# Batch 0's projections inside the last attention steps, the last group's mask on TensorE, and batch 0's FFN beside batch 1's chain

## The chip, the cores and the metric

The kernel runs on the 8 NeuronCores of one Trainium2 chip. Each core works on its own 2 of the 16 batches, and nothing is exchanged between cores. The metric is the device time of the slowest core in microseconds. Five engines of a core matter here: TensorE (PE; PEld is its weight load), VectorE (DVE), ScalarE (ACT), GpSimd (POOL) and SyncE (SP), each with a queue of its own that runs strictly in order and waits on semaphores.

## The reference

For each batch of 256 rows of 256 numbers: a banded attention with 16 heads of 16 (a query sees the keys within 64 positions), a projection with bias and a residual, then a gated FFN of 768 hidden units with a second residual.

```python
x = x + _L0_xattn_ref(_layernorm(x), ctx, ctx, W_proj, b_proj)   # q = norm of x, k = v = ctx
x = x + _L0_ffn_ref(_layernorm(x), w_gate, w_up, w_down)

scores = jnp.einsum('bhqd,bhkd->bhqk', qh, kh) * scale
scores = jnp.where(dist > WINDOW, -jnp.inf, scores)              # WINDOW = 64
attn   = jax.nn.softmax(scores, axis=-1)
y      = jnp.einsum('bhqk,bhkd->bhqd', attn, vh)                 # heads joined again
return y @ W_proj.T + b_proj

gate, up = x @ wg.T, x @ wu.T                                    # weights are int / 127
return (jax.nn.silu(gate) * up) @ wd.T
```

## The kernel before, in words

A batch is two row tiles of 128, so a core has tiles 0 and 1 (batch 0) and 2 and 3 (batch 1). The 32 heads of a core are 8 groups of 4: groups 0 to 3 are batch 0, groups 4 to 7 batch 1. Nothing is scheduled by a tool: each engine's queue is written out by hand, and semaphores tie the queues together. PSUM's 8 banks are assigned by hand too (OUTER 0, INNER 1 and 2, STS 3 to 5, SUMS 6, TURN 7), and a wait often stands for a bank that must come free.

A group g goes through these steps.

- `turn_parts`, `stacking`: queries and keys in 16-bit parts are transposed on TensorE and copied out by VectorE.
- `scores` (L585): masked scores, only to find each row's maximum; `max_inner`, `max_outer` (L422, L418) reduce them on VectorE.
- `neg_turn` (L638), `neg_copy` (L427): the negated maxima are transposed and copied.
- `scoresT` (L650), two heads a call: the maxima (L664) and the transposed scores (L668) are summed in a bank of STS. Head n uses the bank of head n - 3, hence the wait for the exponential of head n - 3.
- `exps` (ScalarE, L309): one exponential for each head.
- `mask` (POOL, L258): sets the probabilities outside the band to zero, four instructions for a whole group, or twice four for the halves of group 7.
- `sum_heads` (TensorE, L685): probabilities times values, with the row sums, into SUMS; `heads_copy` (ScalarE, L313) takes them out.

Then, tile by tile: `heads_turn` (L700, four transposes), `divide` (VectorE, L436 and L438, gives y), `y_turn` (L708), `yT_copy` (VectorE for tiles 0 and 1, ScalarE for 2 and 3), `project` (L717), `residual1` with its statistics (VectorE, L444 and L446). Batch by batch: `spread2` (variance), `root2` (POOL, L267, the inverse root), `norm2` (VectorE, L392), `x2_turn` (L558), `x2_high` (ScalarE, L322) and `x2_low` (VectorE, L461).

The FFN is 13 units: `gate_up(n)` (L744, 8 matmuls), `silu` (ScalarE, L329), `hidden` (VectorE, L469), `hidden_high` (ScalarE, L334), `hidden_low` (POOL L283 in batch 0, VectorE L475 in batch 1), `down(n)` (L757, 4 matmuls). Units 0 to 5 are batch 0, units 6 to 12 batch 1 (the last two are halves).

TensorE's queue from the last attention steps on is in L777 to L820. ScalarE loads the table of Silu with a small activation at L355, between the last exponential and the copies of groups 6 and 7.

Of the kernel before, what the change touches and what calls it, by code (L numbers as in the profile page):

```python
# [15 lines left out]
P = 128  # L16
# [18 lines left out]
G = B * NG  # L35
BLK = WINDOW
BAND = P + WINDOW
VW = 32
# [10 lines left out]
GU_BANK = [STS[n % 3] if n < HT else (*STS, INNER, INNER + 1)[(n - HT) % 5] for n in range(NU)]  # L49
# [6 lines left out]
def build_program():  # L56
# [22 lines left out]
    with es:  # L79
# [66 lines left out]
        s_av, s_ho = sem("heads_summed"), sem("heads_copied")  # L146
        s_hT, s_inv, s_y, s_yT = sem("heads_transposed"), sem("sums_inverted"), sem("y_ready"), sem("y_transposed")
        s_yc = [sem(f"yT_copied{i}") for i in range(NT)]
# [35 lines left out]
        def bank_heads(i):  # L184
            return psum[:, (TURN, TURN, INNER, INNER + 1)[i], :]

        def bank_tile(i):
            return psum[:, INNER + i % QT, :]

        def bank_x2(b, u):  # L190
            return psum[:, ((OUTER, TURN), (OUTER, SUMS))[b][u], :]
# [4 lines left out]
        def bank_down(i):  # L196
            return (psum[:, TURN, 0:D], psum[:, TURN, D:2 * D], psum[:, SUMS, 0:D], psum[:, OUTER, 0:D])[i]

        with nc.Block() as block:
# [15 lines left out]
            def _(pool):  # L215
# [72 lines left out]
            def _(act):  # L288
# [22 lines left out]
                def heads_copy(g):  # L311
                    act.wait_ge(s_av, g + 1)
                    nc.scalar.activation(heads[:, g], psum[:, SUMS, 0:T], ACT.Copy).then_inc(s_ho, 1)  # L313

                def yT_copy(i):
                    act.wait_ge(s_yT, i + 1)
                    nc.scalar.activation(yT[:, i], bank_tile(i)[:, 0:D].rearrange("p (u q) -> p u q", u=DT), ACT.Copy).then_inc(s_yc[i], 1)
# [58 lines left out]
            def _(dve):  # L376
# [56 lines left out]

                def divide(i):
# [42 lines left out]
                def yT_copy(i):  # L477
                    dve.wait_ge(s_yT, i + 1)
                    nc.vector.tensor_copy(yT[:, i], bank_tile(i)[:, 0:D].rearrange("p (u q) -> p u q", u=DT)).then_inc(s_yc[i], 1)
# [30 lines left out]
                for g in range(1, G):  # L510
# [42 lines left out]
            def _(pe):  # L553
# [95 lines left out]

                def scoresT(g, j):  # L650
                    b, p0 = group(g)
                    n = GROUP * g + 2 * j
                    if g == 0 and j == 0:
# [6 lines left out]
                    for q in range(QT):  # L660
                        for c in range(2):
                            if q == 0 and n + c >= 3:
                                pe.wait_ge(s_P, n + c - 2)
                            mm(bank_st(n + c)[:, q * BAND:(q + 1) * BAND], pick[rows(c), j], negT[rows(c), g % 2, q * WINDOW:q * WINDOW + BAND],  # L664
                               start=q == 0, stop=False, skip_group_check=True)
# [7 lines left out]
                def sum_heads(g):  # L673
# [6 lines left out]
                    if g >= 1:  # L680
                        pe.wait_ge(s_ho, g)
                    pe.wait_ge(s_mk, 4 * (g + 1) if g < G - 1 else 4 * g + 8)
                    for q in range(QT):
                        for r in range(GROUP):
                            last = mm(psum[VW * r:VW * (r + 1), SUMS, q * WINDOW:q * WINDOW + BAND], vals[:, b * QT + q, h0 + r, :],  # L685
# [4 lines left out]
                def heads_turn(i):  # L690
                    b, q = divmod(i, QT)
                    pe.wait_ge(s_ho, NG * (b + 1))
# [4 lines left out]
                    else:  # L697
                        pe.wait_ge(s_x1, QT)
# [4 lines left out]
                def y_turn(i):  # L703
                    pe.wait_ge(s_y, i + 1)
                    if i == 0:
                        pe.wait_ge(s_mB, G)
                    for u in range(DT):
                        last = nc.tensor.transpose(bank_tile(i)[:, u * P:(u + 1) * P],  # L708
# [3 lines left out]
                def project(i):  # L712
                    pe.wait_ge(s_yc[i], 1)
                    if i == 0:
                        pe.wait_ge(ld_wp, 16)
                    for u in range(DT):
                        last = mm(bank_tile(i)[:, 0:D], yT[:, i, u, :], wpT[:, u, :], start=u == 0, stop=u == DT - 1)  # L717
                    last.then_inc(s_pr, 1)

                def x2_turn(b):  # L720
                    pe.wait_ge(s_xn2, (b + 1) * QT)
                    if b == 0:
                        pe.wait_ge(s_nc, G)
                        pe.wait_ge(s_y, QT)
                    else:
                        pe.wait_ge(s_xl, b * DT)
                        pe.wait_ge(s_ho, G)
# [3 lines left out]
                def gate_up(n):  # L731
                    b, j, lo, hi = UNITS[n]
                    if n == 0:
                        pe.wait_ge(ld_w[0], 32)
                        pe.wait_ge(ld_w[1], 32)
                        pe.wait_ge(s_P, B * HEADS)
# [32 lines left out]
                for k in range(G):  # L769
# [7 lines left out]
                    if k == G - 1:  # L777
                        heads_turn(1)
# [77 lines left out]
```

## Time and profile before

| | |
|---|---|
| time, median of 3 runs | 81.84 us (81.59 to 82.47) |
| time of the profiled execution | 82.15 us |
| its span, core 3, the slowest | 80.6 us |
| spans of cores 0 to 7 | 79.5, 79.7, 77.7, 80.6, 78.0, 77.0, 78.3, 78.6 us |
| mean granted TensorE clock of cores 0 to 7 | 0.978, 0.979, 1.000, 0.956, 0.971, 1.000, 0.947, 0.975 |
| busy on core 3: PE, PEld, DVE, ACT, POOL | 64.0, 46.5, 46.6, 36.7, 33.0 us |
| chain that ended last, by engine | PE 58%, issue 10%, DVE 9%, ACT 7%, DMA 7%, POOL 4% |

The profiled execution took 1.55 us more than the span of its slowest core (82.15 against 80.6). Times below are from the start of a core's span, and of core 3 where no other is named. The granted clock is a share of 2.4 GHz: 1.00 is 2.4 GHz and 0.50 is 1.2 GHz. A stretch of TensorE that the timeline shows with an "x4" or "x8" counts the records; a matmul of 32-bit data leaves two. Matmuls overlap, so the step from one start to the next is what one costs in a row of them, and the duration is longer.

### The profile page before, as it was taken

To read this page: it belongs to the slowest core of one execution; us is meant where nothing else is said; L and a number is where in the kernel's file an instruction comes from. 1 tells how busy PE (TensorE), PEld (TensorE's weight loads), DVE (VectorE), ACT (ScalarE), POOL (GpSimd) and SP (SyncE) were. 2 spreads that over 40 slices of the span, in tenths; PEclk is the share of its full clock that TensorE was granted. 3 is DMA by queue.
4 is the path that set the end of the run, shared out by engine and by line. 5 is a ranking of instruction groups with operands and counts; after the bars stand their busy time and mean duration, and the time that the engine had idled before them with its cause. 6 is when DMAs were issued, how large, how long until landed. Compare 5 with 4: busy or idle time off the path is not lost.

```text
span 80.6 us, 2662 instructions; the slowest of 8 cores (77.0 to 80.6 us)
## 1 busy us (share of the span) xinstructions
PE 64.0 (79%) x944; PEld 46.5 (58%) x944; DVE 46.6 (58%) x112; ACT 36.7 (45%) x87; POOL 33.0 (41%) x69
## 2 busy tenths in 40 slices
PE   0998459968799999998979794379949975999950
PEld 0998239745465556656545472347828834989710
DVE  0826877598976767674962055662144674158860
ACT  3305829146546464656278841023161353166610
POOL 4700596000859999854636953000033627000000
PEclk9999995699999999999999999965999999999999
DMA  0797079000025527170000000000000000002103
GB/s 0 141 291 255 28 90 106 8 4 8 0 11 95 73 37 77 25 92 13 0 8 0 0 0 0 0 0 8 0 0 0 0 0 4 8 0 82 48 0 130
DMA packets 2316, 3.31 MB, mean 41 GB/s; under 512 B 256, under 2 KB 1664, under 8 KB 2304
## 3 DMA queue, kind: packets, MB, share of 16 engines
q0 software_dynamic: 864, 1.18, 12.1%
q1 hardware_dynamic: 1440, 1.97, 8.0%
q8 instruction: 8, 0.13, 0.6%
q14 instruction: 4, 0.03, 0.1%
HBM read 3.80 MB, written 0.52 MB: 54 GB/s over the span
## 4 chain that ended last, share of the span: by engine, by line
PE 58%; issue 10%; DVE 9%; ACT 7%; DMA 7%; POOL 4%; SPq 0%; DVEq 0%; ACTq 0%; POOLq 0%
PE psum L744 15%; DMA ctxs<-ctx 7%; PE psum L685 6%; PE psum L580 6%; PE psum L757 5%; PE psum L717 4%; PE psum L664 3%; PE psum L614 2%; PE psum L620 2%; POOL probs L258 2%; PE psum L668 2%; PE psum L601 2%; PE psum L647 2%; DVE stack L413 2%; PE psum L700 2%
## 5 line engine op out<-in xcount | busy, mean ns | idle before, releaser
L258 POOL TENSOR_SCALAR_AFFINE_SELECT probs<-probs 128x256 f32<-128x256 f32 (+2 forms) x36 | 16.1, 482 | 13.1 <-ACT probs L309 13.1
L309 ACT ACTIVATE probs<-psum 128x384 f32<-128x384 f32 x32 | 14.0, 488 | 8.7 <-PE psum L668 8.5
L329 ACT ACTIVATE gs<-psum 128x256 f32<-128x256 f32 (+1 forms) x13 | 4.7, 364 | 11.5 <-PE psum L744 11.3
L424 DVE TENSOR_REDUCE neg<-psum 128x4 f32<-128x768 f32 x8 | 7.6, 956 | 2.6 <-PE psum L621 2.6
L469 DVE SCALAR_TENSOR_TENSOR hf<-psum,gs 128x256 f32<-128x256 f32 (+1 forms) x13 | 5.1, 399 | 6.1 <-ACT gs L329 6.1
L764 PE MATMUL psum<-ident 128*128 128x128 f32 x40 | 6.9, 346 | 2.2 <-POOL ident L219 2.2
L283 POOL TENSOR_TENSOR hl<-hf,hh 128x256 f16<-128x256 f32 x6 | 3.9, 667 | 11.4 <-ACT hh L334 11.4
L764 PEld LDWEIGHTS psum<-ident 128*128 128x128 f32 x40 | 6.5, 255 | 2.3 <-issue 2.3
L685 PE MATMUL psum<-probs,vals 128*32 128x192 f32 x128 | 6.9, 330 | 1.0 <-POOL probs L258 0.5
L757 PE MATMUL psum<-wdT,hh 128*128 128x256 f16 x24 | 5.9, 271 | 1.8 <-POOL hl L283 1.3
L744 PE MATMUL psum<-xh,wgT 128*128 128x256 f16 (+1 forms) x26 | 6.7, 285 | 0.5 <-DVE xl L461 0.5
L744 PE MATMUL psum<-xl,wgT 128*128 128x256 f16 (+1 forms) x26 | 6.7, 286 | 0.0
L413 DVE COPY stack<-psum 128x1024 f16<-128x1024 f16 x7 | 4.8, 690 | 3.0 <-PE psum L580 2.9
L744 PE MATMUL psum<-xh,wuT 128*128 128x256 f16 (+1 forms) x26 | 6.5, 279 | 0.0
L664 PE MATMUL psum<-negT,pick 64*128 64x192 f16 x64 | 5.8, 247 | 0.8 <-ACT probs L309 0.5
L744 PE MATMUL psum<-xl,wuT 128*128 128x256 f16 (+1 forms) x26 | 6.4, 275 | 0.0
L313 ACT ACTIVATE heads<-psum 128x256 f32<-128x256 f32 x8 | 3.0, 381 | 7.2 <-PE psum L685 7.2
L334 ACT ACTIVATE hh<-hf 128x256 f16<-128x256 f32 (+1 forms) x13 | 5.1, 398 | 2.6 <-DVE hf L469 2.6
L757 PE MATMUL psum<-wdT,hl 128*128 128x256 f16 x24 | 5.9, 272 | 0.0
L444 DVE TENSOR_TENSOR X<-psum,X 128x256 f32<-128x256 f32 x4 | 1.7, 422 | 6.8 <-PE psum L717 6.8
L420 DVE TENSOR_REDUCE neg<-psum 128x4 f32<-128x512 f32 x8 | 5.5, 681 | 0.0
L668 PE MATMUL psum<-stack 64*128 64x192 f16 x64 | 5.4, 242 | 0.0
(90 smaller groups left out, 150.3 us busy)
## 6 DMA issues: line engine op xcount, KB each, us to landing
X<-x SPq DMA_DIRECT2D x2, 256.0 KB, 5.0
ctxs<-ctx SPq DMA_DIRECT2D x2, 256.0 KB, 5.8
out<-yo SPq DMA_DIRECT2D x4, 128.0 KB, 1.9
wgT<-wg POOLq DMA_DIRECT2D x2, 192.0 KB, 4.6
wuT<-wu POOLq DMA_DIRECT2D x2, 192.0 KB, 3.3
wdT<-wd POOLq DMA_DIRECT2D x2, 192.0 KB, 4.3
wpT<-wp SPq DMA_DIRECT2D x1, 256.0 KB, 6.1
bias_all<-bias SPq DMA_DIRECT2D x1, 128.0 KB, 6.0
```

Of the source, the lines that this page charges most:

```text
L258: nc.gpsimd.affine_select(out=p, in_=p, compare_op=ALU.is_ge, fill=0.0, base=base, pattern=[[0, size], [step, n]], channel_multiplier=cm). ...
L309: nc.scalar.activation(probs[:, n], bank_st(n)[:, 0:2 * BAND], ACT.Exp, scale=DH ** -0.5).then_inc(s_P, 1)
L334: nc.scalar.activation(hh[:, b, j, lo:hi], hf[:, n % GU_BUF, lo:hi], ACT.Copy).then_inc(s_hh, 1)
L413: nc.vector.tensor_copy(stack[:, g].rearrange("p s j t -> p (s j t)"), bank_turn(g)).then_inc(s_stack, 1)
L420: nc.vector.tensor_reduce(max_into(g, 0), bank_outer.rearrange("p (c j k) -> p c j k", c=2, j=2), AX_X, ALU.max, negate=True).then_inc(s_m ...
L424: nc.vector.tensor_reduce(max_into(g, 1), psum[:, INNER:INNER + 2, 0:2 * BAND].rearrange("p c (j k) -> p c j k", j=2), AX_X, ALU.max, nega ...
L664: mm(bank_st(n + c)[:, q * BAND:(q + 1) * BAND], pick[rows(c), j], negT[rows(c), g % 2, q * WINDOW:q * WINDOW + BAND], start=q == 0, stop= ...
L668: last = mm(bank_st(n + c)[:, q * BAND:(q + 1) * BAND], k_of(g, c, j)[:, q * P:(q + 1) * P], q_of(g, c, j)[:, q * WINDOW:q * WINDOW + BAND ...
L685: last = mm(psum[VW * r:VW * (r + 1), SUMS, q * WINDOW:q * WINDOW + BAND], vals[:, b * QT + q, h0 + r, :], probs[:, GROUP * g + r, q * BAN ...
L744: last = mm(bank_gu(n)[:, half * T + lo:half * T + hi], w[:, u, j * P:(j + 1) * P], part[:, b, u, lo:hi], start=u == 0 and v == 0, stop=u ...
L757: last = mm(bank_down(b * QT + q), part[:, b, j, q * P:(q + 1) * P], wdT[:, j, :], start=j == 0 and v == 0 and (b == 1 or q == 0), stop=j ...
L764: mm(psum[:, SUMS, 0:P], ident[:], ident[:], start=True, stop=True)
```

## The change

The attention up to group 5's maxima is as before, but that POOL adds the bias of one tile after each of the groups 0 to 3 (before: two tiles after group 1 and two after group 2). What changes:

1. `heads_turn(1)` goes ahead of `scores(7)`; `divide(1)` goes ahead of group 7's maxima on VectorE. Both `y_turn`s of batch 0 follow `scores(7)` and write one bank (TURN), and one VectorE copy of 512 columns replaces two copies of 256.
2. `project(0)` stands between the two halves of group 7's `scoresT`, and `project(1)` behind the second half, ahead of `sum_heads(6)`. The results go to OUTER and INNER.
3. Group 7 is masked by TensorE: `masksT` adds -1e30 outside the band before the exponential, two matmuls for each head. POOL's eight instructions for group 7 are gone, and `sum_heads(7)` waits for the exponentials alone. Group 6 is now masked in two halves.
4. Group 7's sums have a bank of their own (INNER + 1). Group 6's are copied by VectorE, behind batch 0's `spread2`; ScalarE copies only group 7's.
5. `heads_turn(3)` goes ahead of `x2_turn(0)`. `y_turn(2)` goes ahead of `gate_up(0)`, `y_turn(3)` and `project(2)` ahead of `gate_up(1)`, and `project(3)` ahead of `gate_up(2)`. ScalarE's copies of y for tiles 2 and 3 stand ahead of and behind `silu(0)`; before they stood behind `silu(0)` and `hidden_high(0)`.
6. The 13 units take turns in five banks from the start, where batch 0's had three; `x2_high(1)` stands behind `hidden_high(4)`.

**TensorE, from group 7's scoresT to its sums.** L708 is `y_turn`, L664 and L668 are `scoresT`, L685 is `sum_heads`, L717 is `project`; before, from `y_turn(1)` on:

```order
L708 MATMUL psum<-ident,y 128x128 [waits y_ready]
L708 MATMUL psum<-ident,y 128x128
L664 MATMUL psum<-negT,pick 128x192 [waits probs] x2
L664 MATMUL psum<-negT,pick 128x192 x2
L668 MATMUL psum<-stack 128x192 x4
L685 MATMUL psum<-probs,vals 32x192 [waits neg_copied,heads_copied,probs_masked]
L685 MATMUL psum<-probs,vals 32x192 x7
L717 MATMUL psum<-wpT,yT 128x256 [waits yT_copied0,proj_loaded]
L717 MATMUL psum<-wpT,yT 128x256
L717 MATMUL psum<-wpT,yT 128x256 [waits yT_copied1]
L717 MATMUL psum<-wpT,yT 128x256
L685 MATMUL psum<-probs,vals 32x192 [waits neg_copied,heads_copied,probs_masked]
```

Now, from behind group 6's `scoresT` on (L661 is `masksT`, L702 `sum_heads`, L678 and L682 `scoresT`, L741 `project`):

```order
L661 MATMUL psum<-masks,ident_b 128x192 [waits probs]
L661 MATMUL psum<-masks,ident_b 128x192
L661 MATMUL psum<-masks,ident_b 128x192 [waits probs]
L661 MATMUL psum<-masks,ident_b 128x192
L702 MATMUL psum<-probs,vals 32x192 [waits neg_copied,heads_copied,probs_masked]
L702 MATMUL psum<-probs,vals 32x192 x7
L678 MATMUL psum<-negT,pick 128x192 [waits neg_copied]
L678 MATMUL psum<-negT,pick 128x192 x3
L682 MATMUL psum<-stack 128x192 x4
L741 MATMUL psum<-wpT,yT 128x256 [waits yT0_yT1_copied,proj_loaded,max_outer,max_inner]
L741 MATMUL psum<-wpT,yT 128x256
L661 MATMUL psum<-masks,ident_b 128x192 [waits probs]
```

Four mask matmuls now stand ahead of `sum_heads(5)`, the second pair behind a wait for an exponential of group 6, and `project(0)` comes before the second half of `scoresT` and not behind `sum_heads(6)`.

**TensorE, from batch 1's heads to the first unit of the FFN.** L700 and L721 are `heads_turn`, L558 and L563 are `x2_turn`, L727 is `y_turn`, L744 and L767 are `gate_up`. Before:

```order
L700 MATMUL psum<-ident,heads 128x128 [waits heads_copied,x1_ready]
L700 MATMUL psum<-ident,heads 128x128 x3
L558 MATMUL psum<-ident,xn 128x128 [waits normed2,neg_copied,y_ready]
L558 MATMUL psum<-ident,xn 128x128 x3
L700 MATMUL psum<-ident,heads 128x128 [waits heads_copied,x1_ready]
L700 MATMUL psum<-ident,heads 128x128 x3
L744 MATMUL psum<-xh,wgT 128x256 [waits w_gate_loaded,w_up_loaded,probs,x2_low]
```

Now:

```order
L721 MATMUL psum<-ident,heads 128x128 [waits group6_copied,group7_copied,probs]
L721 MATMUL psum<-ident,heads 128x128 x3
L721 MATMUL psum<-ident,heads 128x128 [waits group6_copied,group7_copied,probs]
L721 MATMUL psum<-ident,heads 128x128 x3
L563 MATMUL psum<-ident,xn 128x128 [waits normed2,yT0_yT1_copied]
L563 MATMUL psum<-ident,xn 128x128 x3
L727 MATMUL psum<-ident,y 128x128 [waits y_ready]
L727 MATMUL psum<-ident,y 128x128
L767 MATMUL psum<-xh,wgT 128x256 [waits w_gate_loaded,w_up_loaded,x2_low]
```

Both `heads_turn`s of batch 1 are now ahead of `x2_turn(0)`, and `y_turn(2)` ahead of the first unit.

**ScalarE, the first units of the FFN.** `gs` is `silu`, `hh` is `hidden_high`, `yT` is `yT_copy`. Before, from `silu(0)` on:

```order
L329 ACTIVATE gs<-psum 128x256 [waits gate_up]
L317 ACTIVATE yT<-psum 128x256 [waits y_transposed]
L329 ACTIVATE gs<-psum 128x256 [waits gate_up] x2
L334 ACTIVATE hh<-hf 128x256 [waits hidden]
L317 ACTIVATE yT<-psum 128x256 [waits y_transposed]
L334 ACTIVATE hh<-hf 128x256 [waits hidden]
```

Now, from `yT_copy(2)` on:

```order
L322 ACTIVATE yT<-psum 128x256 [waits y_transposed]
L334 ACTIVATE gs<-psum 128x256 [waits gate_up]
L322 ACTIVATE yT<-psum 128x256 [waits y_transposed]
L334 ACTIVATE gs<-psum 128x256 [waits gate_up]
L339 ACTIVATE hh<-hf 128x256 [waits hidden]
L334 ACTIVATE gs<-psum 128x256 [waits gate_up]
L339 ACTIVATE hh<-hf 128x256 [waits hidden]
```

`yT_copy(3)` no longer stands behind `silu(2)` and `hidden_high(0)`, but right behind `silu(0)`.

The diff, cut to its core:

```diff
+LAST = GROUP * (G - 1)
...
-GU_BANK = [STS[n % 3] if n < HT else (*STS, INNER, INNER + 1)[(n - HT) % 5] for n in range(NU)]
+GU_BANK = [(INNER, INNER + 1, OUTER, *STS[0:2])[n % 5] for n in range(NU)]
...
 # POOL
-                    mask(g, GROUP)
+                    mask(g, GROUP if g < G - 2 else 2)
                     if g < 4:
                         weights(1 + g // 2, g % 2)
-                    if g in (1, 2):
-                        pool.wait_ge(s_xn1, NT)
-                        pool.wait_ge(ld_bias, 16)
-                        add_bias(2 * (g - 1))
-                        add_bias(2 * (g - 1) + 1)
-                mask(G - 1, 2)
+                        if g == 0:
+                            pool.wait_ge(s_xn1, NT)
+                            pool.wait_ge(ld_bias, 16)
+                        add_bias(g)
...
 # ScalarE
                 nc.scalar.activation(warm[:], eps[:], ACT.Silu)
-                heads_copy(G - 2)
                 heads_copy(G - 1)
                 x2_high(0)
+                yT_copy(2)
                 for n in range(NU):
                     silu(n)
                     if n == 0:
-                        yT_copy(2)
-                    if n == 2:
-                        hidden_high(0)
                         yT_copy(3)
+                    if 1 <= n < NU - 1 and n != HT:
+                        hidden_high(n - 1)
                     if n == HT - 1:
                         x2_high(1)
-                    if 2 <= n < NU - 1 and n != HT:
-                        hidden_high(n - 1)
-                    if n == HT - 1:
                         hidden_high(n)
...
 # VectorE
+                def heads_copy():
+                    dve.wait_ge(s_av, G - 1)
+                    nc.vector.tensor_copy(heads[:, G - 2], psum[:, bank_sums(G - 2), 0:T]).then_inc(s_ho6, 1)
...
                     if g == G - 2:
                         divide(0)
-                    if g == G - 1:
+                    neg_copy(g)
+                    if g == G - 2:
                         divide(1)
-                    neg_copy(g)
-                yT_copy(0)
-                yT_copy(1)
+                yT_copy()
                 residual1(0)
                 residual1(1)
                 spread2(0)
+                heads_copy()
                 norm2(0)
...
 # TensorE
+                def masksT(n):
+                    pe.wait_ge(s_P, n - 2)
+                    band = masks.rearrange("p m k -> p (m k)")
+                    for q in range(QT):
+                        lo = (QT - 1 - q) * WINDOW
+                        mm(bank_st(n)[:, q * BAND:(q + 1) * BAND], ident_b[:], band[:, lo:lo + BAND], start=q == 0, stop=False, skip_group_check=True)
...
                     if k == G - 1:
-                        heads_turn(1)
+                        y_turn(0)
+                        y_turn(1)
                     if k >= 3:
                         sum_heads(k - 3)
                     scoresT(k - 1, 0)
...
                     neg_turn(k)
-                    if k == G - 1:
-                        y_turn(0)
                     scoresT(k - 1, 1)
+                    if k == G - 2:
+                        heads_turn(1)
+                masksT(LAST)
+                masksT(LAST + 1)
                 sum_heads(G - 3)
                 scoresT(G - 1, 0)
-                y_turn(1)
+                project(0)
+                masksT(LAST + 2)
+                masksT(LAST + 3)
                 scoresT(G - 1, 1)
+                project(1)
                 sum_heads(G - 2)
-                project(0)
-                project(1)
                 sum_heads(G - 1)
                 heads_turn(2)
+                heads_turn(3)
                 x2_turn(0)
-                heads_turn(3)
+                y_turn(2)
                 gate_up(0)
-                y_turn(2)
-                gate_up(1)
                 y_turn(3)
                 project(2)
+                gate_up(1)
+                project(3)
                 gate_up(2)
-                project(3)
```

## Rows read from the trace of the kernel before

**Rows 1.** The page, span in 40 slices: granted TensorE clock in tenths.
```profile
PEclk9999995699999999999999999965999999999999
```

**Rows 2.** The chain of waits, core 3: start us, us, what.
```profile
43.03 1.41 POOL probs L258 x3
...
47.23 0.43 DVE X L444
...
67.11 0.68 POOL hl L283
```

**Rows 3.** Timeline, TensorE, 37 to 46 us: start, duration, line, operation [idle before].
```profile
41.43 0.34 PE L664 MATMUL psum<-negT,pick 64*128 64x192 f16 x4
...
42.13 0.86 PE L685 MATMUL psum<-probs,vals 128*32 128x192 f32 x16 [0.19 <-issue]
42.92 0.34 PE L664 MATMUL psum<-negT,pick 64*128 64x192 f16 x4
...
44.15 0.32 PE L664 MATMUL psum<-negT,pick 64*128 64x192 f16 x3 [0.17 <-ACT probs L309]
```

**Rows 4.** Timeline, VectorE, 36 to 70 us.
```profile
37.70 0.42 DVE L438 TENSOR_TENSOR y<-psum,inv 128x256 f32<-128x256 f32 x1
...
38.61 0.96 DVE L424 TENSOR_REDUCE neg<-psum 128x4 f32<-128x768 f32 x1 [0.17 <-PE psum L621]
...
50.58 0.74 DVE L392 TENSOR_SCALAR xn<-X,mv,rstd 128x256 f32<-128x256 f32 x2 [0.97 <-POOL rstd L267]
...
63.80 1.21 DVE L392 TENSOR_SCALAR xn<-X,mv,rstd 128x256 f32<-128x256 f32 x2 [0.59 <-POOL rstd L267]
```

**Rows 5.** Timeline, ScalarE, 42 to 47 us.
```profile
42.03 0.87 ACT L309 ACTIVATE probs<-psum 128x384 f32<-128x384 f32 x2 [0.42 <-PE psum L668]
...
45.56 1.28 ACT L355 ACT_TABLE_LOAD   x1
46.86 0.20 ACT L355 ACTIVATE warm<-eps 128x1 f32<-128x1 f32 x1
```

**Rows 6.** Timeline, GpSimd, 34 to 41 us.
```profile
35.15 1.95 POOL L258 TENSOR_SCALAR_AFFINE_SELECT probs<-probs 128x256 f32<-128x256 f32 x4 [1.20 <-ACT probs L309]
```

**Rows 7.** Timeline, TensorE, 45.5 to 69 us.
```profile
45.92 1.99 PE L717 MATMUL psum<-wpT,yT 128*128 128x256 f32 x8
...
49.47 0.63 PE L700 MATMUL psum<-ident,heads 128*128 128x128 f32 x4 [0.77 <-ACT heads L313]
...
53.27 0.37 PE L744 MATMUL psum<-xh,wgT 128*128 128x256 f16 x1 [0.50 <-DVE xl L461]
...
56.96 1.03 PE L717 MATMUL psum<-wpT,yT 128*128 128x256 f32 x4
...
60.06 1.10 PE L717 MATMUL psum<-wpT,yT 128*128 128x256 f32 x4 [1.20 <-ACT yT L317]
...
65.36 0.63 PE L558 MATMUL psum<-ident,xn 128*128 128x128 f32 x4
...
68.36 0.27 PE L744 MATMUL psum<-xh,wgT 128*128 128x256 f16 x1
```

**Rows 8.** Busy us by engine, granted clock (PEclk), 49 to 57 us, two cores.
```profile
core 3: us, PE busy (x) PEld busy (x) DVE busy (x) ACT busy (x) POOL busy (x), PEclk, DMA share, GB/s
49.00:57.00 8.00, 5.42 (x33) 4.10 (x34) 3.57 (x13) 1.64 (x6) 0.71 (x1) 0.79 0.01 2
...
core 5: us, PE busy (x) PEld busy (x) DVE busy (x) ACT busy (x) POOL busy (x), PEclk, DMA share, GB/s
49.00:57.00 8.00, 5.83 (x43) 4.74 (x44) 3.60 (x11) 2.97 (x9) 0.85 (x2) 1.00 0.01 2
```

**Rows 9.** Timeline, TensorE, core 5.
```profile
51.03 0.27 PE L744 MATMUL psum<-xh,wgT 128*128 128x256 f16 x1 [0.50 <-DVE xl L461]
...
61.73 0.63 PE L558 MATMUL psum<-ident,xn 128*128 128x128 f32 x4
```

**Rows 10.** Timeline, TensorE, core 0.
```profile
43.88 0.86 PE L685 MATMUL psum<-probs,vals 128*32 128x192 f32 x16 [0.49 <-POOL probs L258]
```

More of the change, by code:

```diff
@@ L184, in bank_heads, with bank_y, bank_project, bank_sums @@
         def bank_heads(i):
[L185 to L188 removed]
+            return psum[:, (TURN, TURN, SUMS, STS[2])[i], :]
+        def bank_y(i):
+            return (psum[:, TURN, 0:D], psum[:, TURN, D:2 * D], psum[:, SUMS, 0:D], psum[:, STS[2], 0:D])[i]
+        def bank_project(i):
+            return psum[:, (OUTER, INNER, SUMS, STS[2])[i], 0:D]
         def bank_x2(b, u):
[L191 removed]
+            return psum[:, ((OUTER, TURN), (SUMS, STS[2]))[b][u], :]
+        def bank_sums(g):
+            return SUMS if g < G - 1 else INNER + 1
         def bank_gu(n):
@@ L661, in scoresT @@
                         for c in range(2):
-                            if q == 0 and n + c >= 3:
+                            if q == 0 and n + c >= 3 and not masked:
                                 pe.wait_ge(s_P, n + c - 2)
                             mm(bank_st(n + c)[:, q * BAND:(q + 1) * BAND], pick[rows(c), j], negT[rows(c), g % 2, q * WINDOW:q * WINDOW + BAND],
-                               start=q == 0, stop=False, skip_group_check=True)
+                               start=q == 0 and not masked, stop=False, skip_group_check=True)
                     for q in range(QT):
@@ L679, in sum_heads @@
                         pe.wait_ge(s_vals, b + 1)
-                    if g >= 1:
-                        pe.wait_ge(s_ho, g)
-                    pe.wait_ge(s_mk, 4 * (g + 1) if g < G - 1 else 4 * g + 8)
+                    if g < G - 1:
+                        if g >= 1:
+                            pe.wait_ge(s_ho, g)
+                        pe.wait_ge(s_mk, 4 * (g + 1) if g < G - 2 else 4 * g + 8)
+                    else:
+                        pe.wait_ge(s_P, B * HEADS)
                     for q in range(QT):
                         for r in range(GROUP):
-                            last = mm(psum[VW * r:VW * (r + 1), SUMS, q * WINDOW:q * WINDOW + BAND], vals[:, b * QT + q, h0 + r, :],
+                            last = mm(psum[VW * r:VW * (r + 1), bank_sums(g), q * WINDOW:q * WINDOW + BAND], vals[:, b * QT + q, h0 + r, :],
                                       probs[:, GROUP * g + r, q * BAND:(q + 1) * BAND],
@@ L691, in heads_turn @@
                     b, q = divmod(i, QT)
-                    pe.wait_ge(s_ho, NG * (b + 1))
+                    if b == 0:
+                        pe.wait_ge(s_ho, NG)
+                    else:
+                        pe.wait_ge(s_ho6, 1)
+                        pe.wait_ge(s_ho7, 1)
                     if i == 0:
@@ L703, in y_turn @@
                 def y_turn(i):
-                    pe.wait_ge(s_y, i + 1)
-                    if i == 0:
-                        pe.wait_ge(s_mB, G)
+                    pe.wait_ge(s_y, max(i + 1, QT))
                     for u in range(DT):
-                        last = nc.tensor.transpose(bank_tile(i)[:, u * P:(u + 1) * P],
+                        last = nc.tensor.transpose(bank_y(i)[:, u * P:(u + 1) * P],
                                                    y[:, i].rearrange("p h d -> p (h d)")[:, u * P:(u + 1) * P], ident[:])
@@ L712, in project @@
                 def project(i):
-                    pe.wait_ge(s_yc[i], 1)
+                    if i < QT:
+                        pe.wait_ge(s_yc0, 1)
+                    else:
+                        pe.wait_ge(s_yc[i], 1)
                     if i == 0:
                         pe.wait_ge(ld_wp, 16)
+                        pe.wait_ge(s_mA, G)
+                        pe.wait_ge(s_mB, G)
                     for u in range(DT):
-                        last = mm(bank_tile(i)[:, 0:D], yT[:, i, u, :], wpT[:, u, :], start=u == 0, stop=u == DT - 1)
+                        last = mm(bank_project(i), yT[:, i, u, :], wpT[:, u, :], start=u == 0, stop=u == DT - 1)
                     last.then_inc(s_pr, 1)
@@ L735, in gate_up @@
                         pe.wait_ge(ld_w[1], 32)
+                    if n == 1:
+                        pe.wait_ge(s_ho7, 1)
+                    if n == 3:
                         pe.wait_ge(s_P, B * HEADS)
```

27 lines of the change are left out of this document (12 added, 15 removed).

## The prediction, made before the changed kernel was timed

> **What bounds the kernel now.** I read the granted clock first. It has two dips on core 3 [rows 1]: one at 12 to 16 us and one near 53 to 57. The view by core puts the second one's mean over 49 to 57 us at 0.79, against 1.00 on core 5 [rows 8]; of the eight cores six read 0.79 and two 1.00. So the slowest core has two stretches at 1.2 GHz, and the second lies under the FFN's first units.
>
> Then the chain of waits [rows 2]. Around 43 to 50 us it goes through POOL's mask of group 6, both projections, and the residual of tile 0. TensorE is the engine released, not the one that bounds. The timeline of TensorE shows what follows [rows 7]: both projections from 45.92 us, `heads_turn(2)` at 49.47, the first `gate_up` only at 53.27 (behind norm, turn and split), `project(3)` at 60.06 after 1.20 us of idling for a copy on ScalarE, `x2_turn(1)` at 65.36, and `gate_up(6)`, the first of batch 1, at 68.36. From there the span's last 12.24 us (80.6 less 68.36) are nearly dense. Before `gate_up(6)` stand two waits: VectorE's `norm2(1)`, held until 63.80 [rows 4], and POOL's low parts at 67.11 [rows 2]. So two serial chains bound the middle, batch 0's up to 53.27 and batch 1's up to 68.36. The question is when each ends.
>
> **The change, part by part**, on core 3's clock.
>
> *Bias on POOL.* Four additions are spread over four groups. No group gets more than one more than before in front of its mask, about 0.7 us, and POOL waited 1.20 us for the exponentials ahead of group 4's mask [rows 6]. Cost 0; without that cover it would be at most 0.7 once.
>
> *`heads_turn(1)` early.* It needs y of tile 0, ready at 38.12 [rows 4], so it runs from 38.3 to 38.9 (0.63 for four transposes [rows 7]). `scores(7)`, which started at 37.8, waits behind it until 38.85. On VectorE `divide(1)` (reciprocal, then 0.42, together 0.8) now stands ahead of group 7's maxima: these start at 39.7 and not at 38.61 [rows 4]. The negated maxima, and with them the second half of group 6's `scoresT`, are late by 0.9: 42.3 for 41.43 [rows 3].
>
> *Masks on TensorE.* The trace has no such matmul. Four of 192 columns span 0.34 us, tail included [rows 3]. A pair costs between nothing (inside a wait) and 0.34; I take 0.17, since half of the row's 0.34 is tail; in sum 0.7 of work. Dearer is the wait. `masksT` of the second head needs the third exponential of group 6. These exponentials begin 0.6 after the scores (42.03 for 41.43 [rows 3, 5]), thus at 42.9, and the first of the two is done at 43.4. Queued behind is `sum_heads(5)`: 43.75 for 42.13 [rows 3], 1.6 late. `scoresT` of group 7 starts at 44.5 for 42.92. Then come `project(0)` (about 1.0, half of 1.99 [rows 7]) and two more masks, and the second half of `scoresT` starts at 46.2 for 44.15 [rows 3]: 2.05 late. The last exponential ends at 47.7 for 45.54.
>
> *What this buys.* POOL's masks are gone from the end: two halves of a group, after which `sum_heads(7)` could not run ahead. Now the order is `project(1)` at 46.5, `sum_heads(6)` at 47.5, `sum_heads(7)` at 48.3 (0.79 a step, 42.13 to 42.92 [rows 3]), done at 49.15. ScalarE loads its table from 47.7 to 49.0 and warms it until 49.2 (1.28 and 0.20 [rows 5]), so the load ends together with the sums and the copy of group 7 follows at 49.3. `heads_turn(2)` starts at 49.9 for 49.47, 0.4 late, and `heads_turn(3)` is done at 50.9, under the norm.
>
> In this trace the instruction behind the table load starts 0.02 us after it [rows 5]. The Trainium skill ("ScalarE: Activation LUTs", section What ACT_TABLE_LOAD costs) adds a drain of about 1.38 us to a load of 1.28. By that the copy would come 1.4 later and `x2_turn(0)`, now queued behind both `heads_turn`s, about 0.8 later. The trace agrees with the load and not with the drain, so the sum has none.
>
> *Batch 0's chain.* Before, the residual of tile 0 came 1.31 behind the start of the projections (47.23 less 45.92 [rows 2, 7]) and that of tile 1 0.87 later, at 48.10. Now the later one is bound by `project(1)`: 46.5 and 1.3 are 47.8. From there the steps are the same (VectorE's copy of group 6, 0.42, fits into the 0.97 that it waited for POOL [rows 4]). So the norm goes from 50.58 to 50.3 and `gate_up(0)` from 53.27 to 53.0. **Gain 0.3.** Bounds: nothing, if the table load or a clock dip makes `heads_turn(3)` late, and 1.2, if `masksT` costs no wait.
>
> *Batch 1's chain.* `y_turn(2)` lies in front of `gate_up(0)`, inside the wait for the low part. With a full clock a `gate_up` is 8 steps of 0.11, 0.87. y of tile 3 is ready at 53.9, so: `gate_up(0)` to 53.9, `project(2)` to 55.2, `gate_up(1)` to 56.1, `project(3)` to 57.0. Its input is copied right behind `silu(0)`, by 54.9. Before, it started at 60.06 [rows 7]. The residual and its statistics run at 57.3, the variance is done at 59.0; POOL is busy with the second low part until 59.7 and does the root by 60.4 (0.68 an instruction [rows 2]); `norm2(1)` starts at 60.5 for 63.80. It still holds `hidden(3)` behind it, until 61.25.
>
> TensorE meanwhile: six `gate_up`, two projections, three `down` (0.44 each), in all 8.5 from 53.0 and about 0.3 of waits: `x2_turn(1)` at 61.85 for 65.36. The parts of unit 3 and 4 then come one behind the other as before (0.41 high, 0.68 low): `down(3)` at 63.1, `down(4)` at 63.75, `gate_up(6)` at 64.2 for 68.36. The tail is the same code with the same five banks.
>
> **The sum.** 68.36 less 64.2 is 4.15. Of it 0.3 is batch 0's chain. The clock is the second term: from `gate_up(0)` to `x2_turn(1)` core 3 needs 12.09 (65.36 less 53.27 [rows 7]) and core 5, at the full clock, 10.70 [rows 9], so **1.4** is the dip. The rest, **2.45**, is batch 1's chain that starts earlier. The span becomes 76.45, the profiled time 78.0 (1.55 lies around the span). The median of the runs before is 0.3 below the profiled one, so the forecast is **77.7 us**, a ratio of 0.95.
>
> Whether the dip goes is a choice. It came after the lull between `sum_heads(7)` and `gate_up(0)`: 48.70 to 53.27, in which TensorE did three sets of four transposes. The new lull is 49.15 to 53.0 and holds those three and `y_turn(2)`. Cores 2 and 5 passed the old lull without a dip, so it stands near the edge, and the new one is 0.7 shorter and fuller.
>
> **The rivals.**
>
> 1. *The dip stays under the first units.* For it: six of eight cores had it, and one is enough, since the slowest decides. Against it: the shorter lull. The stretch is full of matmuls now, so it costs at least the same 1.4: 79.1. The Trainium skill ("TensorE: Matmul & The Clock Gate", section Part 4: PE-mode transpose) says that transposes do not count as work for the clock in the way matmuls do; the lull is filled with transposes only, so by that rule the dip stays. The trace is open on it: two cores of eight kept 1.00 through the same transposes. Chance 0.28.
> 2. *Batch 1's chain is not the end of the middle.* If POOL's low parts or `norm2(1)` ahead of `hidden(3)` keep TensorE waiting as long as now (66 to 68 us on the old clock), the 2.45 stays away: 77.7 and 2.45 are 80.2. For it: POOL does the root behind a low part in both. Against: its inputs are 3 us earlier. Chance 0.10.
> 3. *Slower: the clock falls inside attention.* The new waits of TensorE (0.4 before `scores(7)`, 0.3 and 0.9 around the first masks) make a dip there. A dip under dense work cost core 3 1.25: group 6's sums start at 45.13 there and at 43.88 on core 0 [rows 10], which had no early dip. With 1.4 each, three more dips make 81.9 and no change, four make 83.3. It decides from the third on. Against it: no core dips between 20 and 49 us, where such waits recur. Chance 0.04.
> 4. *Nothing gained:* the late `scoresT` and the lull swallow both chains (waits between engines of 0.3 more on each of the dozen handovers): about 81.6. Chance 0.05.
>
> The forecast itself has 0.53.
>
> **Range and chances.** Low end: on the core that decides the early dip may be missing (1.25), 76.45, rounded 76.3. High end: rival 2, 80.2. What a measurement can tell from no change here is about 1%, that is 81.0 to 82.7. Forecast and rivals 1 and 2 lie below; of rival 3 half is slower. With a margin for terms that I sized by neighbours: faster 0.91, same 0.05, slower 0.04.
>
> **What would show each step.** In the changed kernel's profile: `heads_turn(1)` ahead of `scores(7)` and group 7's maxima about 1.1 later; a wait of TensorE for an exponential ahead of a mask, 0.5 or more; mask matmuls with a step of 0.08; `heads_turn(2)` near 49.9 and the copy of group 7 right behind the table load; `gate_up(0)` near 53.0; the granted clock of 50 to 57 us at 1.00 on most cores; `project(3)` at 56 to 57 with no wait for ScalarE; `gate_up(6)` 4 us earlier on core 3, 2.8 on core 5; 12.2 us from there to the end. Wrong would make me: a clock of 0.5 under the first units on every core, or `x2_turn(1)` waiting for `norm2(1)`.

## The result, and the profile after

The changed kernel takes **77.8 us** (median of 4 runs, 77.62 to 78.93) against 82.16 us for the kernel before, timed beside it. The ratio is 0.948, interval 0.939 to 0.957. The forecast was 77.7, the range 76.3 to 80.2. The profiled execution took 77.68 us, and the span of its slowest core, now core 4, is 76.1 us.

The page of the profile after (its head, busy time by engine, and the granted clock in 40 slices):

```profile
span 76.1 us, 2669 instructions; the slowest of 8 cores (74.5 to 76.1 us)
...
PE 62.2 (82%) x952; PEld 45.5 (60%) x952; DVE 46.7 (61%) x112; ACT 36.3 (48%) x86; POOL 31.3 (41%) x65
...
PEclk9999999999999999999999999999999999999999
```

Both dips of [rows 1] are gone from the slowest core. The view of 49 to 57 us reads 1.00 on all eight cores, where six read 0.79 before [rows 8]. Core 4's row, with its busy us by engine ahead of the clock:

```profile
49.00:57.00 8.00, 6.42 (x45) 4.97 (x46) 5.00 (x15) 2.70 (x8) 0.97 (x2) 1.00 0.01 2
```

TensorE's timeline on core 4, from the start of batch 0's heads to `gate_up(6)` (start, duration, line, operation, idle before):

```profile
35.77 0.63 PE L721 MATMUL psum<-ident,heads 128*128 128x128 f32 x4 [0.31 <-ACT heads L318]
...
37.44 0.63 PE L721 MATMUL psum<-ident,heads 128*128 128x128 f32 x4 [0.39 <-DVE y L443]
...
42.12 0.34 PE L661 MATMUL psum<-masks,ident_b 128*128 128x192 bf16 x2
42.85 0.33 PE L661 MATMUL psum<-masks,ident_b 128*128 128x192 bf16 x2 [0.40 <-ACT probs L314]
43.24 0.86 PE L702 MATMUL psum<-probs,vals 128*32 128x192 f32 x16
...
45.43 0.49 PE L661 MATMUL psum<-masks,ident_b 128*128 128x192 bf16 x4
45.86 0.34 PE L678 MATMUL psum<-negT,pick 64*128 64x192 f16 x4
...
46.29 1.13 PE L741 MATMUL psum<-wpT,yT 128*128 128x256 f32 x4
47.35 1.51 PE L702 MATMUL psum<-probs,vals 128*32 128x192 f32 x32
49.84 1.06 PE L721 MATMUL psum<-ident,heads 128*128 128x128 f32 x8 [0.98 <-DVE heads L437]
...
52.64 0.27 PE L767 MATMUL psum<-xh,wgT 128*128 128x256 f16 x1 [0.56 <-DVE xl L466]
...
55.65 1.03 PE L741 MATMUL psum<-wpT,yT 128*128 128x256 f32 x4
...
61.32 0.60 PE L563 MATMUL psum<-ident,xn 128*128 128x128 f32 x4
62.71 0.27 PE L780 MATMUL psum<-wdT,hh 128*128 128x256 f16 x1 [0.79 <-POOL hl L288]
...
63.77 0.27 PE L767 MATMUL psum<-xh,wgT 128*128 128x256 f16 x1
```

`project(3)`, ahead of which TensorE idled 1.20 us for ScalarE at 60.06 [rows 7], starts at 55.65 with no wait. A wait for POOL's low part of unit 3 remains ahead of `down(3)` (0.79), and a new one for an exponential stands ahead of the second mask (0.40). Before, a second wait for POOL, for the low part of unit 4, stood ahead of `down(4)` on core 3, the row below; now 0.2 are left between the two (`down(3)` and `down(4)` start at 62.71 and 63.34, and four matmuls take 0.44):

```profile
67.92 0.27 PE L757 MATMUL psum<-wdT,hh 128*128 128x256 f16 x1 [0.53 <-POOL hl L283]
```

The absolute times of two executions can't be laid side by side, since a core reaches its first `heads_turn` anywhere from 34.1 to 36.8 us over all kernels here, though nothing ahead of it differs but where POOL adds the bias. So I use three distances, read from TensorE's timeline: A, from the first `heads_turn` to `gate_up(0)`; B, from there to `gate_up(6)`; C, from there to the end of the span. Wherever the clock is full, A and B repeat from core to core, mostly within 0.05 us and at most 0.2. C does not: it goes from 12.15 to 12.97 over all kernels. Its first part does repeat (TensorE's last matmul ends 9.51 or 9.52 behind `gate_up(6)` on every core of the kernel before and of the changed one); what varies is mostly the end, in which the last result is sent out.

| kernel, core | first heads_turn | A | B | C | span |
|---|---|---|---|---|---|
| before, core 3 (slowest) | 36.60 | 16.67 | 15.09 | 12.24 | 80.6 |
| before, core 5 (full clock) | 34.34 | 16.69 | 13.70 | 12.27 | 77.0 |
| after, core 4 (slowest) | 35.77 | 16.87 | 11.13 | 12.33 | 76.1 |

The difference of the two slowest cores is 0.83 earlier at the first `heads_turn`, 0.20 more in A, 1.39 less in B by the clock (15.09 on core 3 to 13.70 on core 5), 2.57 less in B by the order (13.70 to 11.13) and 0.09 more in C: in sum 4.5, and 80.6 less 76.1 is 4.5.

### The profile page after: what moved, and what is told of

It reads as the page before. It is cut to its first block, busy times and chain, and to the rows that moved or that the text cites. A ratio compares the mean times of both kernels' runs of the same rounds, so it can differ in the third digit from the quotient of the medians.

```text
span 76.1 us, 2669 instructions; the slowest of 8 cores (74.5 to 76.1 us)
## 1 busy us (share of the span) xinstructions
PE 62.2 (82%) x952; PEld 45.5 (60%) x952; DVE 46.7 (61%) x112; ACT 36.3 (48%) x86; POOL 31.3 (41%) x65
## 4 chain that ended last, share of the span: by engine, by line
PE 59%; DVE 12%; issue 10%; ACT 7%; DMA 6%; POOL 1%; DVEq 0%; ACTq 0%; POOLq 0%
PE psum L767 13%; PE psum L702 7%; DMA X<-x 6%; PE psum L780 5%; PE psum L741 5%; PE psum L678 5%; PE psum L585 4%; PE psum L721 3%; PE psum L619 3%; PE psum L682 3%; PE psum L625 2%; PE psum L606 2%; PE psum L652 2%; DVE xn L393 1%; DVE mv L389 1%
## 5 line engine op out<-in xcount | busy, mean ns | idle before, releaser
L265 POOL TENSOR_SCALAR_AFFINE_SELECT probs<-probs 128x256 f32<-128x256 f32 (+2 forms) x32 | 14.2, 481 | 12.2 <-ACT probs L314 12.2
L702 PE MATMUL psum<-probs,vals 128*32 128x192 f32 x128 | 6.7, 330 | 0.4
L678 PE MATMUL psum<-negT,pick 64*128 64x192 f16 x64 | 5.7, 247 | 1.2 <-DVE negT L430 0.9
L767 PE MATMUL psum<-xh,wgT 128*128 128x256 f16 (+1 forms) x26 | 6.1, 264 | 0.6 <-DVE xl L466 0.6
L767 PE MATMUL psum<-xl,wgT 128*128 128x256 f16 (+1 forms) x26 | 6.1, 264 | 0.0
L767 PE MATMUL psum<-xl,wuT 128*128 128x256 f16 (+1 forms) x26 | 6.1, 265 | 0.0
L767 PE MATMUL psum<-xh,wuT 128*128 128x256 f16 (+1 forms) x26 | 6.1, 264 | 0.0
L682 PE MATMUL psum<-stack 64*128 64x192 f16 x64 | 5.4, 243 | 0.0
L678 PEld LDWEIGHTS psum<-negT,pick 64*128 64x128 f16 x64 | 2.1, 94 | 5.0 <-issue 4.9
```

Source lines behind the costliest of these rows:

```text
L265: nc.gpsimd.affine_select(out=p, in_=p, compare_op=ALU.is_ge, fill=0.0, base=base, pattern=[[0, size], [step, n]], channel_multiplier=cm). ...
L682: last = mm(bank_st(n + c)[:, q * BAND:(q + 1) * BAND], k_of(g, c, j)[:, q * P:(q + 1) * P], q_of(g, c, j)[:, q * WINDOW:q * WINDOW + BAND ...
L702: last = mm(psum[VW * r:VW * (r + 1), bank_sums(g), q * WINDOW:q * WINDOW + BAND], vals[:, b * QT + q, h0 + r, :], probs[:, GROUP * g + r, ...
L767: last = mm(bank_gu(n)[:, half * T + lo:half * T + hi], w[:, u, j * P:(j + 1) * P], part[:, b, u, lo:hi], start=u == 0 and v == 0, stop=u ...
```

## The experiments

Ten kernels were made, and the changed one was timed once more as a yardstick. All were run in three groups, each beside the kernel before (medians 82.3, 81.55 and 82.49). Where a kernel is within 1% of another I go by A and B. They are given for cores at the full clock:

| kernel | A | B | median us | ratio to before, interval |
|---|---|---|---|---|
| before | 16.67 | 13.70 | | |
| changed, timed again | 16.87 | 11.13 | 77.74 | 0.954 (0.941 to 0.967) |
| e1 FFN order only | 16.67 | 11.21 | 79.07 | 0.963 (0.949 to 0.976) |
| e2 attention part only | 16.87 | 13.70 | 81.15 | 0.990 (0.980 to 0.999) |
| e3 changed, POOL masks | 16.00 to 16.17 | 11.12 to 11.22 | 76.96 | 0.946 (0.940 to 0.953) |
| e4 before, lull filled with matmuls | 16.64 | 13.70 | 80.50 | 0.981 (0.971 to 0.992) |
| e5 before, lull filled with transposes | 16.64 | 13.70 | 80.65 | 0.983 (0.973 to 0.992) |
| e6 changed, mask behind sums | 16.34 | 11.13 | 77.97 | 0.959 (0.951 to 0.967) |
| e7 changed, norm behind hidden(3) | 16.87 | 10.58 | 77.71 | 0.957 (0.949 to 0.964) |
| e8 both | 16.35 | 10.58 | 76.64 | 0.945 (0.942 to 0.948) |
| e9 e3 and norm behind hidden(3) | 16.00 to 16.18 | 10.58 to 10.68 | 76.34 | 0.942 (0.925 to 0.959) |
| e10 e9 and x2_turn(1) earlier | 16.00 to 16.18 | 11.3 | 76.99 | 0.947 (0.937 to 0.957) |

**e1 and e2: each half of the change alone.** e1 is the kernel before with the FFN's order of the change on TensorE and ScalarE, banks untouched:

```diff
+                y_turn(2)
                 gate_up(0)
-                y_turn(2)
-                gate_up(1)
                 y_turn(3)
                 project(2)
+                gate_up(1)
+                project(3)
                 gate_up(2)
-                project(3)
```

with ScalarE's `yT_copy(2)` ahead of `silu(0)` and `yT_copy(3)` behind it, `hidden_high(0)` behind `silu(1)`, and `x2_high(1)` behind `hidden_high(4)`. e2 is the changed kernel with these lines and ScalarE's order as before.

> The kernel before with only the new order of the FFN's first units (y_turn, project and ScalarE's copies of tiles 2 and 3 ahead of the units, as in the change; banks, attention and masks as before). Theory (the gain is batch 1's chain, which starts earlier): from the first gate_up to gate_up(6) 11.1 to 11.6 us on a core at the full clock, where the kernel before has 13.7 and the change 11.13; gate_up(0) stays where it was, 16.7 behind heads_turn(0); time about 79.6 to 80.0, and most cores still with the clock dip. Rival (the attention part carries the gain): 81.3 or more.

> The changed kernel with the FFN's first units in the order of before (y_turn(2) behind gate_up(0), project(2) behind gate_up(1), project(3) behind gate_up(2), ScalarE's copies as before). Theory: from gate_up(0) to gate_up(6) about 13.7 us at the full clock, as before; gate_up(0) 16.9 behind heads_turn(0); no clock dip on most cores; time about 80.5 to 81. Rival (the attention part carries the gain): below 79.5.

e1: B is 11.2 on the five cores at the full clock, A is 16.67, and three of eight cores still show 0.79 over 49 to 57 us, fewer than the "most" that were expected. Its 79.07 is 0.5 below what was expected. e2: B 13.70 on all eight cores and A 16.87; all eight read 1.00; 81.15, a little above what was expected. The theory holds: the 2.5 us of B belong to the FFN's order alone, TensorE's and ScalarE's together. The attention part gives nothing in A (it costs 0.20), and what it brings to the time is the clock.

**e4 and e5: the lull filled.** In the kernel before (the extra results are written to a free bank and never used; e5 has `nc.tensor.transpose` of `ident`, 12 and 4 of them, in place of the matmuls):

```diff
                 heads_turn(2)
+                warm_up(6)
                 x2_turn(0)
                 heads_turn(3)
+                warm_up(2)
```

> The kernel before with idle TensorE time filled: 6 matmuls of ident by ident (128 columns, 32-bit, result unused) behind heads_turn(2) and 2 more ahead of gate_up(0). Theory (the dip costs 1.4 and comes from the lull): the granted clock of 49 to 57 us is 1.00 on all cores, time about 80.7. Rival (the dip is bound to place or power and not to the lull): six of eight cores keep it, 82.2.

> As the filled kernel, but the lull is filled with 12 and 4 transposes of ident (128x128, 32-bit) in place of the matmuls, about the same TensorE time. If transposes hold the clock as matmuls do: no dip, time about 80.7. If they do not count: the dip stays on most cores, 82.2.

Granted clock over 49 to 57 us, first core 3 of the filled kernel with matmuls (e4), then core 6 of the one with transposes (e5). In both kernels all eight cores read 1.00, and B is 13.70 on all sixteen.

```profile
49.00:57.00 8.00, 7.17 (x57) 6.28 (x58) 3.83 (x14) 1.98 (x6) 0.71 (x1) 1.00 0.01 2
```

```profile
49.00:57.00 8.00, 7.16 (x58) 5.84 (x56) 4.18 (x12) 2.10 (x7) 0.54 (x1) 1.00 0.01 2
```

So the dip comes from the lull, and work in it, of no use otherwise, is worth about 1.7 us to the kernel before (80.50 and 80.65 against 82.3). Sixteen transposes kept the clock up as eight matmuls did.

The lull of the kernel before holds twelve transposes in 4.6 us, with idle time between them. The fall to 1.2 GHz does not wait for its end on every core. On cores 0 and 1 it comes up to 0.3 behind the start of `gate_up(0)`, on cores 3 and 7 0.3 and 0.6 ahead of it, but on core 4 already at 49.5 and on core 6 at 49.6, when of the twelve only `heads_turn(2)`'s four had run. Core 4's `x2_turn(0)` shows it, with 1.09 for four transposes that take 0.63 at the full clock:

```profile
49.58 1.09 PE L558 MATMUL psum<-ident,xn 128*128 128x128 f32 x4 [1.58 <-DVE xn L392]
```

Such a core pays less in B (14.31 and 14.07, for 15.09 on core 3), since part of its dip lies in the lull. e2 adds that a shorter lull is enough: the same twelve transposes between the end of `sum_heads(7)` and `gate_up(0)`, in 3.8 us and not 4.6, left all eight cores at 1.00.

**e3: group 7's mask on POOL again.** The first line is POOL's, the others are TensorE's; the waits that go with them (`scoresT` of group 7 for the exponentials, `sum_heads(7)` for the mask) are left out here.

```diff
+                mask(G - 1, 2)
                 pool.wait_ge(s_half, 1)
                 root2(0)
...
-                masksT(LAST)
-                masksT(LAST + 1)
                 sum_heads(G - 3)
                 scoresT(G - 1, 0)
                 project(0)
-                masksT(LAST + 2)
-                masksT(LAST + 3)
                 scoresT(G - 1, 1)
```

> The changed kernel with group 7 masked by POOL again (two halves of four instructions, as before) and no mask matmuls; all else as changed. Theory (the masks are not on the path, the chain of batch 0 runs over project(1)): the waits of TensorE for exponentials ahead of the masks go (0.4) and the mask matmuls too (0.3 or more), so project(1) is 0.5 earlier; sum_heads(7) waits for POOL until about 12.9 behind heads_turn(0) and the heads_turns behind it end about when x2_turn(0) could start; gate_up(0) 16.5 to 17.0 behind heads_turn(0), time within 0.3 of the change (77.5 to 78.1). Rival (the mask on TensorE is what lets the end of attention run): gate_up(0) 17.7 or more behind, time 78.6 or more.

TensorE's timeline on core 7 of it, whose first `heads_turn` is at 35.65 (L703 is `sum_heads`, L742 `project`, L564 `x2_turn`, L768 `gate_up`), then POOL's, and then VectorE's `norm2(0)`, first here and then in the changed kernel (core 4):

```profile
42.49 0.86 PE L703 MATMUL psum<-probs,vals 128*32 128x192 f32 x16 [0.24 <-POOL probs L265]
...
45.21 1.13 PE L742 MATMUL psum<-wpT,yT 128*128 128x256 f32 x4
...
47.78 0.86 PE L703 MATMUL psum<-probs,vals 128*32 128x192 f32 x16 [0.65 <-POOL probs L265]
...
50.28 0.60 PE L564 MATMUL psum<-ident,xn 128*128 128x128 f32 x4
...
51.82 0.27 PE L768 MATMUL psum<-xh,wgT 128*128 128x256 f16 x1 [0.36 <-DVE xl L467]
```

```profile
44.88 1.25 POOL L265 TENSOR_SCALAR_AFFINE_SELECT probs<-probs 128x128 f32<-128x128 f32 x4 [0.29 <-ACT probs L315]
46.38 1.25 POOL L265 TENSOR_SCALAR_AFFINE_SELECT probs<-probs 128x128 f32<-128x128 f32 x4 [0.24 <-ACT probs L315]
```

```profile
49.00 0.74 DVE L394 TENSOR_SCALAR xn<-X,mv,rstd 128x256 f32<-128x256 f32 x2 [0.61 <-POOL rstd L274]
```

```profile
50.09 0.74 DVE L393 TENSOR_SCALAR xn<-X,mv,rstd 128x256 f32<-128x256 f32 x2 [0.61 <-POOL rstd L274]
```

`project(1)` is 9.56 behind the first `heads_turn` and not 10.52 (46.29 less 35.77), and A is 0.7 to 0.9 shorter than the change's. `sum_heads(7)` does wait 0.65 for POOL, but most of that wait lies beside batch 0's residual, root and norm. `x2_turn(0)`, behind both `heads_turn`s, starts 1.28 behind `norm2(0)` where the change has 0.99, so at most 0.3 of it counts. So both were off: theory said no difference within 0.3, rival said slower, and the mask on TensorE is a loss of 0.7 to 0.9. Without it the attention part is worth 0.5 to 0.7 in A against the kernel before (16.67). That this comes from the projections, which no longer stand behind group 6's sums, is my reading; no run moved them alone. The mask eats the gain and 0.2 more.

**e6, e7, e8: two waits of the change removed.** e6 puts `masksT(LAST + 1)` behind `sum_heads(G - 3)`. e7 is one figure on VectorE:

```diff
-                    if n == 2:
+                    if n == 3:
                         norm2(1)
```

> The changed kernel with the second masksT behind sum_heads(5) and not ahead of it. Theory (its wait of 0.4 for an exponential delays all that follows): group 7's scoresT, project(1) and gate_up(0) come 0.3 to 0.4 earlier, gate_up(0) 16.5 behind heads_turn(0), time about 77.4. Rival (the path runs over group 6's copy on VectorE or the table load): no change, 77.8.

> The changed kernel with VectorE's norm2(1) behind hidden(3) and not ahead of it, so that hidden(3) runs while POOL does the root. Theory: hidden(3) 1.8 earlier, TensorE's wait of 0.79 for the low part of unit 3 goes, gate_up(6) comes 0.5 to 0.8 earlier (10.3 to 10.6 behind gate_up(0)), time about 77.1. Rival (batch 1's norm and split bound gate_up(6)): 0.2 or less, 77.6 or more.

> Both of these edits together. Theory: the gains add, since they lie in different stretches: about 1.0, time 76.8. Rival: one of them is hidden, 77.2 or more.

By the distances both edits do what was expected, e6 a little more: it takes 0.53 from A (0.3 to 0.4 expected), e7 takes 0.55 from B (0.5 to 0.8 expected), and e8 has both. VectorE of e7 on core 1, `hidden(3)` (58.25) now beside POOL's root (58.34 to 59.03), `norm2(1)` behind it:

```profile
58.25 0.42 DVE L474 SCALAR_TENSOR_TENSOR hf<-psum,gs 128x256 f32<-128x256 f32 x1 [0.27 <-ACT gs L334]
59.15 0.99 DVE L393 TENSOR_SCALAR xn<-X,mv,rstd 128x256 f32<-128x256 f32 x2 [0.48 <-POOL rstd L274]
```

By the medians only e8 shows it (76.64, expected 76.8); e6 and e7 missed their expected times (77.97 for 77.4, 77.71 for 77.1). e6 alone had 77.97, no better than the change: in its profiled run the slowest core is one that reached `heads_turn` at 36.78 with a mean clock of 0.955, a dip before the stretches in question. A gain of 0.5 in one stretch is less than the start of a core varies, so the medians of single edits say nothing here. And not all of the gain reaches the end: TensorE's last matmul ends 9.51 behind `gate_up(6)` in the change, but 9.61 to 9.77 in e7 and e8 and 9.66 on six cores of e6, so 0.1 to 0.26 is given back behind the last landmark.

**e9 and e10, beside the change timed again.** e9 is e3 with e7's edit. e10 also puts `x2_turn(1)` ahead of `down(2)` and `x2_high(1)` ahead of `hidden_high(4)`.

> The changed kernel unaltered, as the yardstick beside the next two: gate_up(0) 16.9 behind heads_turn(0), gate_up(6) 11.1 behind gate_up(0), time 77.6 to 78.0. Under the rival that the two kernels beside it are only luck of the start of a run, all three have the same two distances.

> The changed kernel with group 7's mask on POOL again and norm2(1) behind hidden(3). Theory (the two lie in different stretches and add): gate_up(0) 16.0 to 16.2 behind heads_turn(0), gate_up(6) 10.6 behind gate_up(0), 1.3 us off the change, time 76.4. Rival (with the earlier start POOL or the split takes the gain back): 77.0 or more.

> The kernel before this one, with x2_turn(1) ahead of down(2) and x2_high(1) ahead of hidden_high(4). Theory (the split of batch 1 bounds gate_up(6)): x2_turn(1) 0.4 and gate_up(6) 0.3 to 0.6 earlier, 10.0 to 10.3 behind gate_up(0), time 76.0. Rival (down(4) in front of gate_up(6) waits for POOL's low part, which now comes later by a 0.65 of the high parts): no gain or a loss of 0.3.

e9 is the fastest: 76.34 us, 1.4 below the change in the same group (77.74) and 6 below the kernel before. Its A is e3's and its B is e7's, up to 0.1. For e10 the rival was right, and dearer than it said: B goes up by 0.7. Its core 1, POOL first, then TensorE (L782 is `down(4)`, L769 `gate_up(6)`):

```profile
61.73 1.29 POOL L289 TENSOR_TENSOR hl<-hf,hh 128x256 f16<-128x256 f32 x2 [1.23 <-ACT hh L340]
```

```profile
62.54 0.27 PE L782 MATMUL psum<-wdT,hh 128*128 128x256 f16 x1 [0.93 <-POOL hl L289]
...
62.97 0.27 PE L769 MATMUL psum<-xh,wgT 128*128 128x256 f16 x1
```

The high part of unit 4 now comes behind the split, POOL idles 1.23 for it, and `down(4)`, which stands ahead of `gate_up(6)`, waits 0.93.

## Why the prediction came out, point by point

- **The time.** 77.7 forecast, 77.8 measured, on the side that was forecast. That it is so close is luck in part: one term was 0.5 too good, and against it the early dip, which I had kept for the low end only, was not there on the core that decided (first `heads_turn` at 35.77 for 36.60, 0.83). The 1.25 that I had put on that dip compared core 3 with core 0, and cores without such a dip differ as well (34.34 on core 5, 35.55 on core 1). Nor did the median lie 0.3 below the profiled time, as I took from the kernel before; it lies 0.1 above.
- **Batch 0's chain** (forecast a gain of 0.3) missed: it lost 0.20. The mis-sized step is "Masks on TensorE". `project(1)` came 10.52 behind the first `heads_turn` for a forecast of 9.9 (46.5 less 36.60). Of the 0.6, 0.3 was there at `sum_heads(5)`: it was 1.94 late (7.47 behind the first `heads_turn` for 5.53) in place of 1.6, since group 6's exponentials began 0.15 later than forecast and the mask that waits for the first of them another 0.13 (0.40 of waiting measured, "0.5 or more" written). The other 0.3 lies between the sums and `project(1)`, most of it in two steps: two pairs of masks take 0.43 (45.43 to 45.86) for 0.34, 0.11 a matmul for 0.08, and `scoresT` behind them 0.43 (45.86 to 46.29) for 0.3. The missing row was a matmul of 192 columns with a full 128x128 weight load ahead of it; I used L664's, which loads 64 rows and runs beside its neighbour. And I never asked what the masks buy: e3 shows that POOL could have kept them at a gain of 0.7 or more, since most of its wait lies beside the residual and norm. That question belongs behind every moved step.
- **The clock** (1.4 forecast). 1.39 is the same difference of two cores of the kernel before that the forecast used, now over all of B; the test of it by runs is e4 and e5, 1.7 on the medians. The choice to let the dip go was right on all eight cores of both profiles of the changed kernel. Rival 1 was its opposite; by the rule of the Trainium skill ("TensorE: Matmul & The Clock Gate", section Part 4: PE-mode transpose) that transposes do not count as matmuls do, the dip had to stay. The trace disagrees, for these 32-bit transposes, in e5: eight cores of eight at 1.00 with nothing but transposes added. That the new lull, shorter by 0.7 (measured 0.8), is safe was argued in the prediction. e2 bears it out, with eight cores of eight at 1.00 even without `y_turn(2)`; e1 shows that the old lull with only `y_turn(2)` more is not safe, with three cores of eight at 0.79.
- **Batch 1's chain** (2.45 forecast) measured 2.57, and its inner steps came close, counted from `gate_up(0)`: `x2_turn(1)` at 8.68 (forecast 8.85), `hidden(3)` behind `norm2(1)` at 8.19 (8.25), B itself 11.13 (11.2). e1 shows that it is the FFN's order alone. At the full clock 2.02 of it is there at `x2_turn(1)` (10.70 before), most of it the 1.20 ahead of `project(3)`; the other 0.55 lies behind it, where the wait ahead of `down(4)` shrank. There `hidden_high(4)` now goes ahead of `x2_high(1)` on ScalarE; the prediction had this in its times but did not name it, and e10, which turns that order back (and moves `x2_turn(1)` up), has a wait of 0.93 ahead of `down(4)` again. Rival 2 did not come: the wait for the low part of unit 3 is as long as before (0.79 for 0.81) but ends 3 us earlier, counted from the first `heads_turn` of the two slowest cores, and e7 shows what it was still worth (0.55).
- **The table load.** The copy of group 7 comes 0.13 behind the end of the sums (47.35 and 1.51 in the timeline above), and the load had ended by then:

```profile
47.35 1.28 ACT L360 ACT_TABLE_LOAD   x1
48.64 0.20 ACT L360 ACTIVATE warm<-eps 128x1 f32<-128x1 f32 x1
...
48.99 0.38 ACT L318 ACTIVATE heads<-psum 128x256 f32<-128x256 f32 x1
```

  The next instruction starts 0.01 after the load, so the drain that the Trainium skill adds ("ScalarE: Activation LUTs", section What ACT_TABLE_LOAD costs) is not in this trace either. What `heads_turn(2)` did wait for is VectorE's copy of group 6 (0.98, the row at 49.84 above), which I had put beside POOL's root; both copies end within 0.1 us of each other, so it made no difference.
- **POOL's bias, `heads_turn(1)`, rivals 3 and 4.** `scoresT` of group 6 came 5.72 behind the first `heads_turn`, forecast 5.7. No core of the profiled run dipped between 20 and 49 us, so rival 3 did not come. The bias alone was not tried apart.

## What to carry to other kernels

Where a program's start varies by more than an edit is worth, measure the edit as a distance between two landmarks of one engine, core by core, and leave the medians for sums of edits. Follow the gain past the last landmark too: in e7 0.1 of 0.55 was given back behind it. Work moved from an idle engine to the one that paces the stretch must take away a wait that ends last there: here the mask on TensorE took away one that lay for the most part beside another chain, and cost 0.7 to 0.9 us. In front of an in-order queue's wait, look for an instruction of the other chain that is ready (e7, one figure, 0.55 us), and ask who stands behind it before pulling anything ahead (e10).

## What the runs showed of the hardware

A lull of TensorE that is not empty can still cost the clock: a stretch of 4.6 us with twelve transposes in it brought 1.2 GHz on six cores of eight, on four of them at or near its end and on two after its first four transposes, and that was 1.4 us of time on the slowest. With eight unused matmuls or sixteen unused transposes in it, the kernel before was 1.8 and 1.7 us faster by the medians; the same twelve transposes in 3.8 us (e2) left all eight cores at 2.4 GHz. Which cores dip stays open: with the same instructions, cores 4 and 3 dipped (first `heads_turn` at 34.53 and 36.60), cores 5 and 2 did not (34.34 and 34.94). Cores of one execution reach the first `heads_turn` up to 2.7 us apart (34.09 and 36.78 in e6).
